# An attention and expert layer on one core: inverses of the softmax sums turned once for two heads, joined features scaled by VectorE

## The chip, the core and the metric

The kernel runs on one core of a Trainium2 chip (trn2). The metric is device time in microseconds (us) of one launch, inputs and outputs in device memory. Engines: TensorE (matmuls, PE in the profile; PEld are its weight loads), VectorE (DVE), ScalarE (ACT), GpSimd (POOL) and SyncE (SP, which here only issues DMAs). Each runs its own instructions in order and waits on semaphores. Matmuls write to PSUM, the small memory that VectorE and ScalarE read besides SBUF.

## The reference

```
x = layernorm(x + attention(x))          # x: 2048 tokens of 512 features, f32
x = layernorm(x + experts(x))            # shared part + 6 of 64 experts for each token

attention: q, k, v = x Wq + bq, x Wk + bk, x Wv + bv       # 8 heads of 64
           weights = softmax(q k^T / sqrt(8))              # over 2048 keys
           feats   = weights v                             # heads side by side: 512 features
           result  = feats Wo + bo
```

The softmax's division by the row's sum may be made before or after the product with v; the kernel makes it after.

## The kernel before

The launch has three stages: projections to q, k and v (to about 150 us), attention (to about 940 us), then the experts. The change is in attention and in the way from there to the experts.

**Attention.** 2048 queries are cut in eight chunks of 256, each with eight heads: 64 heads of 128x2 rows (two tiles of 128 queries). A head is four steps. Each engine has a loop over s, the step in which scores are made; r = s - 6 is the step in which the exponentials are turned, r - 1 the one of the product with v. In a step,

- TensorE turns eight 128x128 blocks of the exponentials (L1590), makes four score products of 512 columns (L1603), then eight products with v (L1628), the values and probabilities being split in a high and a low part;
- ScalarE copies the turned blocks (L963, the high part p_hi) and makes exponentials of the scores of three steps ago (L980), with the sum of each row;
- VectorE subtracts for the low part (L1303, p_lo: two halves in an even step, one in an odd one, the other half is GpSimd's L803), then reads the scores of this step, with the minimum of each row (L1328).

The turned blocks and the scores take three PSUM slots in turn: the score products of a step wait for p_lo of the step before (its slot), and the turning of a step for the minimum two steps back (wait_bank).

**The end of a head.** In the second step of a head (u = 1) VectorE adds the two half sums of each row (L1339) and takes the inverse (L1342, 128x2). In the fourth (u = 3), behind the product with v, TensorE turns the inverses, broadcast over 128 columns, into the bank misc (L1638), so that each query's inverse stands in all partitions of its column. ScalarE copies that to the tile scaled (L987). In the next step VectorE multiplies it by the head's features in pv_acc (L1311); this reading of pv_acc is called evacuation in this document. A DMA of SP brings the lower half of the partitions up (L651), GpSimd adds the two halves (L821), and for an odd head a second DMA puts the result in partitions 64 to 127 of feats (L657), so that a pair of heads fills 128 partitions.

**The end of a chunk.** Behind a chunk's last head the output product, residual, layernorm, choice of experts, ranking and the scatter of the rows run beside the next chunk's heads (chunk_end in each engine). Each engine's generator is called twice in each step and counts ticks from the step of the chunk's last evacuation, step 0. Work set for an even tick n comes at the end of step n / 2. Work for an odd tick n comes at the start of step (n + 1) / 2 on VectorE, and on TensorE in the middle of it, behind the score products. So out_project(0), tick 5, stands in the middle of step 3, and add_resid(0), tick 6, at the end of step 3. The two query tiles of a chunk are routed from tick P0 = 14 and P1 = 38. All small products of the chunk end use the bank misc, in the order in which TensorE's program has them: each waits until the last reader of misc is done (wait_misc). The last chunk's end (last_end) runs beside the experts' first products.

Of the kernel before, what the change touches and what calls it, by code (L numbers as in the profile page):

```python
# [7 lines left out]
F32 = mybir.dt.float32  # L8
# [28 lines left out]
def build(nc, x, x_t, Wq, bq, Wk, bk, Wv, bv, Wo, bo, w_gate, w_sup, w_sdown, w_up, w_down, out):  # L37
# [21 lines left out]
    with ctx:  # L59
        def sb(name, shape, dt=F32, stack=ctx):  # L60
            return stack.enter_context(nc.sbuf_tensor(name, shape, dt))
# [19 lines left out]
        code_row = sb("code_row", [P, NT, TOPK])  # L81
        zeros = sb("zeros", [P, ZW])
        weight_of = sb("weight_of", [P, NT, TOPK])
# [31 lines left out]
        row_sum = sb("row_sum", [P, 2, QT, 2], F32, att)  # L115
        row_inv = sb("row_inv", [P, QT], F32, att)

# [9 lines left out]
        bias_k = sb("bias_k", [P, KC], F32, pro)  # L127
        bias_q = sb("bias_q", [P, KC], F32, pro)
        pro.close()

# [13 lines left out]
        class Routing:  # L144
# [19 lines left out]
        routings[0].over_turned(x1_t)  # L164
        scat = [sb(f"scat{j}", [P, TOPK], U32, att) for j in range(2)]
        att.close()

# [52 lines left out]
        a_xhi, a_whi, a_khi, a_qhi, a_vhi = (sem(f"act_{n}") for n in ("x_hi", "w_hi", "k_hi", "q_hi", "v_hi"))  # L220
        a_exp, a_phi, a_copy, a_spread = (sem(f"act_{n}") for n in ("exp", "p_hi", "p_copy", "spread"))
        a_x1t, a_score = sem("act_x1_turned"), sem("act_score")
        a_suphi, a_rhi, a_uphi, a_gate, a_y = (sem(f"act_{n}") for n in ("sup_hi", "rows_hi", "up_hi", "gate", "y"))
        v_xlo, v_wlo, v_klo, v_qlo, v_vadd, v_vlo = (sem(f"dve_{n}") for n in (
            "x_lo", "w_lo", "k_lo", "q_lo", "v_add", "v_lo"))
        v_min, v_lo, v_sum, v_inv, v_scaled = (sem(f"dve_{n}") for n in ("min", "p_lo", "sum", "inverse", "scaled"))
        v_resid, v_norm = sem("dve_resid"), sem("dve_norm")
# [483 lines left out]
        def gpsimd(e):  # L711
# [43 lines left out]
            def chunk_end(c):  # L755
                to = ticks()
                yield from to(10)
                root(c, 0)
                yield from to(P0 + 1)
                root(c, 1)  # L760
                yield from to(P0 + 15)
                count(c, 0)
                yield from to(P1)
                e.wait_ge(v_route[0], K_ROUTE * c + 12)
                if c == 0:
                    e.wait_ge(d_zero, 16 * E)
                scatter(c, 0, 0)
                scatter(c, 0, 1)
                yield from to(P1 + 2)
                scatter(c, 0, 2)  # L770
                scatter(c, 0, 3)
                yield from to(P1 + 4)
                scatter(c, 0, 4)
                scatter(c, 0, 5)
                yield from to(P1 + 15)
# [87 lines left out]
        def scalar(e):  # L863
# [88 lines left out]
            for s in range(LAST + LAG + 2):  # L952
# [29 lines left out]
                side_step(jobs)  # L982
                if 0 <= r < LAST and u == 3:
                    e.wait_ge(p_spread, m + 1)
                    if m:
                        head_out(e, m - 1)
                    e.activation(scaled[:, :], misc[:, 0:QC], ACT.Copy).then_inc(a_spread, 1)  # L987

# [91 lines left out]
        def vector(e):  # L1080
# [161 lines left out]
            def route(c, j, clock, start):  # L1242
                for tick, part in ((6, score_experts), (8, choose), (10, mark), (12, mark_any), (15, pick_rank),
                                   (16, write_codes), (17, find_place), (19, find_slots), (21, sum_top), (23, share)):
                    yield from clock(start + tick)
                    part(c, j)

            def last_end(c):
                to = ticks()
                yield from to(after(-1, 1))  # L1250
                add_resid(c, 0)
# [18 lines left out]
            def chunk_end(c):  # L1270
                to = ticks()
                yield from to(6)
                add_resid(c, 0)
                yield from to(8)
                measure(c, 0)
                yield from to(10)
                add_resid(c, 1)
                yield from to(12)
                measure(c, 1)
# [13 lines left out]
            for s in range(LAST + LAG + 2):  # L1293
# [12 lines left out]
                if mv >= 0 and uv == STEPS - 1:  # L1306
                    e.wait_ge(a_spread, mv + 1)
                    e.wait_ge(p_pv, 4 * mv + 4)
                    if mv:
                        head_out(e, mv - 1)  # L1310
                    e.tensor_tensor(scaled[:, :], pv_acc[:, 0:QC], scaled[:, :], ALU.mult).then_inc(v_scaled, 1)  # L1311
                    if mv % H == H - 1 and mv // H < END:
                        jobs.append(chunk_end(mv // H))
                if s == LAST + 5:
                    e.wait_ge(a_suphi, 1)
# [19 lines left out]
                elif s == V_LATE + 1:  # L1335
                    low_v(NS - 1)
                if 0 <= r < LAST and u == 1:
                    e.wait_ge(a_exp, 4 * m + 4)
                    e.tensor_tensor(row_inv[:, :], row_sum[:, m % 2, :, 0], row_sum[:, m % 2, :, 1],  # L1339
                                    ALU.add).then_inc(v_sum, 1)  # L1340
                    e.wait_ge(v_sum, m + 1)
                    e.reciprocal(row_inv[:, :], row_inv[:, :]).then_inc(v_inv, 1)  # L1342
                side_step(jobs)
# [105 lines left out]
        def tensor(e):  # L1449
# [61 lines left out]
            def out_project(c, j):  # L1511
                e.wait_ge(d_wo, 16)
                head_out(e, c * H + H - 1)
                head_out(e, c * H + H - 2)
                wait_misc(reads_of(c, j))
# [23 lines left out]
            def rank(c, j):  # L1539
# [6 lines left out]
                reads_of(c, j).append((v_route[j], K_ROUTE * c + 8))  # L1546

            def last_end(c):
                to = ticks()
                yield from to(after(-1, 1))  # L1550
                out_project(c, 0)
# [12 lines left out]
            def chunk_end(c):  # L1564
                to = ticks()
                yield from to(5)
                out_project(c, 0)
                yield from to(9)
                out_project(c, 1)
                for j, start in ((0, P0), (1, P1)):  # L1570
# [3 lines left out]
                    gate_scores(c, j)  # L1574
                    yield from to(start + 14)
                    rank(c, j)
# [3 lines left out]
            for s in range(LAST + LAG + 2):  # L1580
# [13 lines left out]
                if s < LAST:  # L1594
# [11 lines left out]
                    if s < V_LATE:  # L1606
                        make_v(NS - V_LATE + s)
                side_step(jobs)
                rv = s - LAG - 1
# [23 lines left out]
                side_step(jobs)  # L1633
                if 0 <= r < LAST and u == 3:
                    e.wait_ge(v_inv, m + 1)
                    wait_misc()
                    for j in range(QT):
                        made = e.transpose(misc[:, j * P:(j + 1) * P], row_inv[:, j:j + 1].to_broadcast([P, P]),  # L1638
                                           ident[:, :])
                    made.then_inc(p_spread, 1)  # L1640
                    misc_read.append((a_spread, m + 1))

# [152 lines left out]
```

## Time and profile before

| | |
|---|---|
| time, median of 3 runs | 1293.19 us (1291.58 to 1297.32) |
| the profiled execution: time, span | 1291.94 us, 1290.2 us |
| TensorE: matmuls, weight loads | 1256.0 us, 1059.1 us |
| VectorE, ScalarE, GpSimd | 998.0, 919.6, 513.2 us |
| mean granted clock of TensorE | 0.996 |

The span goes from the first to the last instruction. Times of engines are busy times; matmuls are pipelined and their ends are modelled. In the timeline a row gives the start in us from the span's start, the duration, the engine, line and operation, what is written and read, and in brackets the idle time of the engine ahead of it.

### The profile page before, as it was taken

The page shows a single profiled execution, that of the slowest core. Times are in us where ns is not written, and L with a number is a line of the kernel's source. Part 1 is how long each engine was busy: PE and PEld are TensorE (multiplying, and loading weights), DVE is VectorE, ACT ScalarE, POOL GpSimd, SP SyncE. Part 2 cuts the span into 40 slices and gives each one's busy share as a digit, 9 for nine tenths or more (in the row PEclk, how much of TensorE's full clock was granted, in tenths as well). Part 3 has the DMA queues.
Part 4 walks back from the last instruction along what each step waited for, and adds up shares of the span by engine and source line. Part 5 has one row for each costly group of instructions (what it writes and reads, how often), then busy time and mean ns, then how long its engine had stood idle before and what let it go on. Part 6 is the DMA issues. An engine that isn't in the chain of part 4 may idle for free. (4 is left out here: it accounts for less than half of the span.)

```text
span 1290.2 us, 24164 instructions
## 1 busy us (share of the span) xinstructions
PE 1256.0 (97%) x8128; PEld 1059.1 (82%) x8128; DVE 998.0 (77%) x1891; ACT 919.6 (71%) x1643; POOL 513.2 (40%) x508
## 2 busy tenths in 40 slices
PE   7999999999999999999999999999988999999896
PEld 5888799889889889989989989989866877777642
DVE  5623688789889979979979979979866777776387
ACT  5521589778878878868868868878833877778343
POOL 0002223234524524524533533542543666666412
PEclk9999999999999999999999999999999999999998
DMA  8788466212424424333423433444567999997698
GB/s 280 257 285 292 152 189 228 71 42 85 146 66 138 147 68 139 125 90 109 147 81 104 152 90 91 154 134 124 173 258 289 389 387 386 371 354 257 238 425 335
DMA packets 90951, 253.14 MB, mean 196 GB/s; under 512 B 16824, under 2 KB 39480, under 8 KB 87504
## 3 DMA queue, kind: packets, MB, share of 16 engines
q1 hardware_dynamic: 70608, 196.78, 45.2%
q0 software_dynamic: 17920, 50.62, 10.2%
q10 hardware_dynamic: 2304, 4.20, 0.8%
q8 instruction: 69, 1.13, 0.4%
q14 instruction: 50, 0.41, 0.1%
HBM read 177.87 MB, written 134.91 MB: 242 GB/s over the span
## 5 line engine op out<-in xcount | busy, mean ns | idle before, releaser
L963 ACT ACTIVATE p_hi<-slot 128x512 fp32r<-128x512 f32 x512 | 278.5, 596 | 108.9 <-PE slot L1590 105.5
L803 POOL TENSOR_TENSOR p_lo<-prob,p_hi 128x512 fp32r<-128x512 f32 x128 | 166.2, 1298 | 441.6 <-ACT prob L965 441.4
L1603 PE MATMUL slot<-k_stack,q_stack 128*128 128x512 f32 x1024 | 300.2, 415 | 0.0
L980 ACT ACTIVATE prob<-prob,row_min 128x1024 f32<-128x1024 f32 x256 | 296.8, 1159 | 0.1
L1303 DVE TENSOR_TENSOR p_lo<-slot,p_hi 128x512 fp32r<-128x512 f32 x384 | 251.1, 682 | 53.0 <-ACT p_hi L963 51.2
L1590 PE MATMUL slot<-ident,prob 128*128 128x128 f32 x2048 | 265.8, 273 | 1.3 <-ACT prob L980 1.3
L1628 PE MATMUL pv_acc<-p_hi,v_pair 128*128 128x256 f32 x1024 | 263.0, 290 | 2.6 <-POOL p_lo L803 1.8
L1628 PE MATMUL pv_acc<-p_lo,v_pair 128*128 128x256 f32 x1024 | 253.7, 281 | 0.0
L1590 PEld LDWEIGHTS slot<-ident,prob 128*128 128x128 f32 x2048 | 229.4, 141 | 1.9 <-issue 1.7
L1628 PEld LDWEIGHTS pv_acc<-p_hi,v_pair 128*128 128x128 f32 x1024 | 192.6, 188 | 16.0 <-issue 5.6
L1628 PEld LDWEIGHTS pv_acc<-p_lo,v_pair 128*128 128x128 f32 x1024 | 192.8, 188 | 12.9 <-issue 3.3
L1603 PEld LDWEIGHTS slot<-k_stack,q_stack 128*128 128x128 f32 x1024 | 174.0, 190 | 23.4 <-issue 0.2
L845 POOL DMA_INDIRECT y_hbm<-y_out,row_at x128 | 141.9, 1109 | 87.6 <-ACT y_out L1020 54.4
L1328 DVE TENSOR_SCALAR_CACHE_REDUCE prob<-slot,row_min 128x1024 f32<-128x1024 f32 x128 | 163.1, 1275 | 0.3
L1328 DVE TENSOR_SCALAR_CACHE_REDUCE prob<-slot 128x1024 f32<-128x1024 f32 x128 | 155.4, 1214 | 0.0
L1357 DVE TENSOR_TENSOR rows_lo<-slot,rows_hi 128x1024 fp32r<-128x1024 f32 x69 | 84.3, 1224 | 56.8 <-ACT rows_hi L996 55.8
L1020 ACT ACTIVATE y_out<-slot 128x1024 f32<-128x1024 f32 x64 | 62.3, 1024 | 44.6 <-PE slot L1701 44.6
L751 POOL DMA_INDIRECT disp_hbm<-resid,scat x84 | 83.0, 988 | 21.7 <-issue 21.0
L1653 PEld LDWEIGHTS slot<-ident,rows_all 128*128 128x128 f32 x576 | 64.6, 143 | 28.8 <-issue 22.9
L1653 PE MATMUL slot<-ident,rows_all 128*128 128x128 f32 x576 | 76.6, 278 | 3.5 <-DMA rows_all<-disp_hbm 3.1
L996 ACT ACTIVATE rows_hi<-slot 128x1024 fp32r<-128x1024 f32 x69 | 70.5, 1025 | 13.1 <-PE slot L1653 13.1
L965 ACT ACTIVATE prob<-slot 128x512 f32<-128x512 f32 x128 | 77.4, 605 | 0.0
(194 smaller groups left out, 1971.2 us busy)
## 6 DMA issues: line engine op xcount, KB each, us to landing
disp_hbm<-zero_hbm SPq DMA_DIRECT2D x64, 518.0 KB, 6.5
rows_all<-disp_hbm SPq DMA_DIRECT2D x64, 518.0 KB, 14.3
y_hbm<-zero_hbm SPq DMA_DIRECT2D x48, 512.0 KB, 4.2
got<-y_hbm SPq DMA_DIRECT2D x15, 1536.0 KB, 19.1
q_stack<-q_hbm SPq DMA_DIRECT2D x128, 128.0 KB, 3.1
up_pair<-in_L_ffn_w_up SPq DMA_DIRECT2D x32, 512.0 KB, 11.1
down_w<-in_L_ffn_w_down SPq DMA_DIRECT2D x32, 256.0 KB, 13.5
q_hbm<-q_hi SPq DMA_DIRECT2D x8, 512.0 KB, 2.7
```

The lines of the kernel that those rows point to most:

```text
L751: e.indirect_dma_start(disp_hbm, bass.IndirectOffsetOnAxis(scat[j][:, k:k + 1], 0), sent_of_chunk(c, j), None, bounds_check=E * CAP - 1, o ...
L803: e.tensor_tensor(p_lo[1][:, 2:4, :], prob[:, m % 2, :, (4 * u + 2) * P:(4 * u + 4) * P], p_hi[1][:, 2:4, :].bitcast(F32), ALU.subtract).t ...
L845: e.indirect_dma_start(y_hbm, bass.IndirectOffsetOnAxis(row_at[:, 2 * g + t:2 * g + t + 1], 0), y_out[y][:, t, :], None, bounds_check=T * ...
L963: e.activation(p_hi[b][:, two, :], view[:, two, :], ACT.Copy).then_inc(a_phi, 1)
L980: e.activation(keys, keys, ACT.Exp, bias=row_min[:, me % 2, j, 1:2], scale=-1.0, accum_out=row_sum[:, me % 2, j, half:half + 1]).then_inc( ...
L1303: e.tensor_tensor(p_lo[b][:, two, :], view[:, two, :], p_hi[b][:, two, :].bitcast(F32), ALU.subtract).then_inc(v_lo, 1)
L1328: e.tensor_scalar(prob[:, ms % 2, j, half * HALF:(half + 1) * HALF], slot_of_take("scores", s)[:, :], -1.0 / SCALE, first, ALU.mult, ALU.m ...
L1357: e.tensor_tensor(rows_lo[f % LEAD][:, :, :], slot_of_take("flip", f)[:, :].rearrange("p (k q) -> p k q", k=KC), rows_hi[f % LEAD][:, :, : ...
L1590: made = e.transpose(view[:, t, j * P:(j + 1) * P], prob[:, m % 2, j, (4 * u + t) * P:(4 * u + t + 1) * P], ident[:, :])
L1603: made = e.matmul(slot[:, n * BANK:(n + 1) * BANK], qs[:, part, j * P:(j + 1) * P], k_stack[:, ms % H, keys], start=part == 0, stop=part == 1)
L1628: made = e.matmul(pv_acc[:, 0:QC], v_pair[:, kt, mv % H, :], src[:, t, :], start=kt == 0 and part == 0, stop=kt == NT - 1 and part == 1)
L1653: made = e.transpose(view[:, k, t, :], rows[rows_of_item(f)][:, t, k * P:(k + 1) * P], ident[:, :])
```

## The change

The sums go to a tile of their own, row_total, and the inverse is written 64 times side by side for each row: row_inv becomes 128 x 2 x 128, with one head of a pair in columns 0 to 63 and the other in 64 to 127. It is made at u = 2 instead of u = 1. TensorE turns it once for a pair (spread, two transposes for two heads instead of four): partitions 0 to 63 of misc then hold one head's inverses, 64 to 127 the other's. ScalarE's copy goes. The evacuation becomes a plain copy of pv_acc to scaled. The joined features of a pair are multiplied by misc in place (weigh), in step 3 of every second head, and the output product waits for that. In the chunk's end the output products come two ticks later, the residual's sums and moments one or two, and the ranking of the second tile and what follows it two. For the last pair spread and weigh stand in last_end. The tile zeros moves to another place in SBUF.

```diff
-        row_inv = sb("row_inv", [P, QT], F32, att)
+        row_total = sb("row_total", [P, QT], F32, att)
+        row_inv = sb("row_inv", [P, QT, 2 * D], F32, att)
...
 # ScalarE
-                if 0 <= r < LAST and u == 3:
-                    e.wait_ge(p_spread, m + 1)
-                    if m:
-                        head_out(e, m - 1)
-                    e.activation(scaled[:, :], misc[:, 0:QC], ACT.Copy).then_inc(a_spread, 1)
...
 # VectorE
-                for tick, part in ((6, score_experts), ... (12, mark_any), (15, pick_rank),
-                                   (16, write_codes), (17, find_place), (19, find_slots), (21, sum_top), (23, share)):
+                for tick, part in ((6, score_experts), ... (12, mark_any), (15 + 2 * j, pick_rank),
+                                   (16 + 2 * j, write_codes), (17 + 2 * j, find_place), (19 + 2 * j, find_slots),
+                                   (21 + 2 * j, sum_top), (23 + 2 * j, share)):
...
+            def weigh(pair):
+                e.wait_ge(g_join, 2 * pair + 2)
+                e.wait_ge(d_feats, 16 * (pair + 1))
+                e.wait_ge(p_spread, pair + 1)
+                e.tensor_tensor(feats[:, pair % (H // 2), :], feats[:, pair % (H // 2), :], misc[:, 0:QC],
+                                ALU.mult).then_inc(v_feats, 1)
...
             def chunk_end(c):
-                yield from to(6)
+                yield from to(8)
                 add_resid(c, 0)
-                yield from to(8)
+                yield from to(9)
                 measure(c, 0)
-                yield from to(10)
+                yield from to(12)
                 add_resid(c, 1)
-                yield from to(12)
+                yield from to(13)
                 measure(c, 1)
...
-                    e.wait_ge(a_spread, mv + 1)
                     e.wait_ge(p_pv, 4 * mv + 4)
                     if mv:
                         head_out(e, mv - 1)
-                    e.tensor_tensor(scaled[:, :], pv_acc[:, 0:QC], scaled[:, :], ALU.mult).then_inc(v_scaled, 1)
+                    e.tensor_copy(scaled[:, :], pv_acc[:, 0:QC]).then_inc(v_scaled, 1)
...
+                if r >= 10 and r % 8 == 3:
+                    weigh(r // 8 - 1)
...
-                if 0 <= r < LAST and u == 1:
+                if 0 <= r < LAST and u == 2:
                     e.wait_ge(a_exp, 4 * m + 4)
-                    e.tensor_tensor(row_inv[:, :], row_sum[:, m % 2, :, 0], row_sum[:, m % 2, :, 1],
+                    if m:
+                        e.wait_ge(v_inv, m)
+                    e.tensor_tensor(row_total[:, :], row_sum[:, m % 2, :, 0], row_sum[:, m % 2, :, 1],
                                     ALU.add).then_inc(v_sum, 1)
                     e.wait_ge(v_sum, m + 1)
-                    e.reciprocal(row_inv[:, :], row_inv[:, :]).then_inc(v_inv, 1)
+                    if m >= 2:
+                        e.wait_ge(p_spread, m // 2)
+                    e.reciprocal(row_inv[:, :, m % 2 * D:(m % 2 + 1) * D],
+                                 row_total[:, :].unsqueeze(2).to_broadcast([P, QT, D])).then_inc(v_inv, 1)
...
 # TensorE
             def out_project(c, j):
-                head_out(e, c * H + H - 1)
-                head_out(e, c * H + H - 2)
+                e.wait_ge(v_feats, (c + 1) * H // 2)
...
+            def spread(pair):
+                e.wait_ge(v_inv, 2 * pair + 2)
+                wait_misc()
+                for j in range(QT):
+                    made = e.transpose(misc[:, j * P:(j + 1) * P], row_inv[:, j, :], ident[:, :])
+                made.then_inc(p_spread, 1)
+                misc_read.append((v_feats, pair + 1))
...
             def chunk_end(c):
-                yield from to(5)
+                yield from to(7)
                 out_project(c, 0)
-                yield from to(9)
+                yield from to(11)
                 out_project(c, 1)
...
-                    yield from to(start + 14)
+                    yield from to(start + 14 + 2 * j)
                     rank(c, j)
...
+                if r >= 10 and r % 8 == 2:
+                    spread(r // 8 - 1)
...
-                if 0 <= r < LAST and u == 3:
-                    e.wait_ge(v_inv, m + 1)
-                    wait_misc()
-                    for j in range(QT):
-                        made = e.transpose(misc[:, j * P:(j + 1) * P], row_inv[:, j:j + 1].to_broadcast([P, P]),
-                                           ident[:, :])
-                    made.then_inc(p_spread, 1)
-                    misc_read.append((a_spread, m + 1))
```

GpSimd's count of the second tile moves from tick P1 + 15 to P1 + 17.

## Rows read from the trace of the kernel before

**Rows 1.** The page's header.

```profile
span 1290.2 us, 24164 instructions
```

**Rows 2.** Timeline of TensorE's weight loads (PEld) in a plain head.

```profile
208.87 0.90 PEld L1590 LDWEIGHTS slot<-ident,prob 128*128 128x128 f32 x8
209.73 0.77 PEld L1603 LDWEIGHTS slot<-k_stack,q_stack 128*128 128x128 f32 x4
...
211.63 0.90 PEld L1590 LDWEIGHTS slot<-ident,prob 128*128 128x128 f32 x8
...
217.14 0.23 PEld L1638 LDWEIGHTS misc<-ident,row_inv 128*128 128x128 f32 x2
217.34 0.91 PEld L1590 LDWEIGHTS slot<-ident,prob 128*128 128x128 f32 x8
```

**Rows 3.** Windows between evacuations: length, busy PE, PEld, DVE, ACT, POOL; sum: eight heads.

```profile
209.22:220.45 11.23, 11.23 (x85) 10.52 (x84) 9.30 (x17) 10.29 (x21) 3.30 (x3) 1.00 0.69 220
...
484.46:495.79 11.33, 11.33 (x87) 10.57 (x85) 11.30 (x22) 10.10 (x19) 3.52 (x4) 1.00 0.27 75
...
519.54:531.15 11.61, 11.56 (x87) 10.63 (x86) 11.31 (x22) 10.11 (x19) 3.53 (x4) 1.00 0.37 104
...
sum 100.08, PE 100.03 PEld 89.91 DVE 88.14 ACT 82.09 POOL 42.18; mean PE 12.50 PEld 11.24 DVE 11.02 ACT 10.26 POOL 5.27
```

**Rows 4.** Timeline of VectorE in the plain head of rows 2.

```profile
213.06 1.29 DVE L1303 TENSOR_TENSOR p_lo<-slot,p_hi 128x512 fp32r<-128x512 f32 x2
```

**Rows 5.** Groups by line and form: count, busy us, mean ns of one, idle before.

```profile
L1339 DVE TENSOR_TENSOR row_inv<-row_sum 128x2 f32<-128x2 f32 x64 | 28.8, 451 | 0.0
...
L1342 DVE RECIPROCAL row_inv<-row_inv 128x2 f32<-128x2 f32 x64 | 10.6, 166 | 2.2
...
L1148 DVE TENSOR_TENSOR resid<-misc,resid 128x512 f32<-128x512 f32 x14 | 9.7, 692 | 16.3 <-PE misc L1517 16.3
...
L1169 DVE RECIPROCAL score<-score 128x64 f32<-128x64 f32 x15 | 8.3, 553 | 0.5
```

**Rows 6.** Timeline of VectorE in steps 4 and 5 of a chunk's end.

```profile
457.25 0.42 DVE L1311 TENSOR_TENSOR scaled<-pv_acc,scaled 128x256 f32<-128x256 f32 x1 [0.40 <-issue]
...
458.79 0.69 DVE L1152 BATCH_NORM_STATS2 moments<-resid 128x6 f32<-128x512 f32 x1
...
459.80 0.68 DVE L1303 TENSOR_TENSOR p_lo<-slot,p_hi 128x512 fp32r<-128x512 f32 x1
```

**Rows 7.** Second DMA of an odd head (timeline of SP), and landing times of all.

```profile
224.58 0.50 SPq L657 DMA_DIRECT2D feats<-moved  x1
...
DMA to landing us min/median/max: 1.9/2.2/4.4
```

**Rows 8.** Timeline of VectorE in steps 12 to 27 of that chunk's end.

```profile
482.78 1.29 DVE L1303 TENSOR_TENSOR p_lo<-slot,p_hi 128x512 fp32r<-128x512 f32 x2 [0.24 <-ACT p_hi L963]
484.46 0.42 DVE L1311 TENSOR_TENSOR scaled<-pv_acc,scaled 128x256 f32<-128x256 f32 x1 [0.39 <-issue]
...
492.23 0.69 DVE L1303 TENSOR_TENSOR p_lo<-slot,p_hi 128x512 fp32r<-128x512 f32 x1
...
504.45 0.55 DVE L1161 TENSOR_SCALAR resid<-resid,moments 128x512 f32<-128x512 f32 x1
...
517.87 1.29 DVE L1303 TENSOR_TENSOR p_lo<-slot,p_hi 128x512 fp32r<-128x512 f32 x2 [0.22 <-ACT p_hi L963]
519.54 0.42 DVE L1311 TENSOR_TENSOR scaled<-pv_acc,scaled 128x256 f32<-128x256 f32 x1 [0.39 <-issue]
...
527.67 0.68 DVE L1303 TENSOR_TENSOR p_lo<-slot,p_hi 128x512 fp32r<-128x512 f32 x1
```

**Rows 9.** Timeline of TensorE's weight loads in steps 16 and 20.

```profile
493.56 0.77 PEld L1603 LDWEIGHTS slot<-k_stack,q_stack 128*128 128x128 f32 x4
...
505.59 0.59 PEld L1526 LDWEIGHTS misc<-ident,resid 128*128 128x128 f32 x4
```

More of the change, by code:

```diff
@@ L81, in build @@
         code_row = sb("code_row", [P, NT, TOPK])
-        zeros = sb("zeros", [P, ZW])
         weight_of = sb("weight_of", [P, NT, TOPK])
@@ L128, in build @@
         bias_q = sb("bias_q", [P, KC], F32, pro)
+        zeros = sb("zeros", [P, ZW], F32, pro)
         pro.close()
@@ L220, in build @@
         a_xhi, a_whi, a_khi, a_qhi, a_vhi = (sem(f"act_{n}") for n in ("x_hi", "w_hi", "k_hi", "q_hi", "v_hi"))
-        a_exp, a_phi, a_copy, a_spread = (sem(f"act_{n}") for n in ("exp", "p_hi", "p_copy", "spread"))
+        a_exp, a_phi, a_copy = (sem(f"act_{n}") for n in ("exp", "p_hi", "p_copy"))
         a_x1t, a_score = sem("act_x1_turned"), sem("act_score")
@@ L225, in build @@
             "x_lo", "w_lo", "k_lo", "q_lo", "v_add", "v_lo"))
-        v_min, v_lo, v_sum, v_inv, v_scaled = (sem(f"dve_{n}") for n in ("min", "p_lo", "sum", "inverse", "scaled"))
+        v_min, v_lo, v_sum, v_inv, v_scaled, v_feats = (sem(f"dve_{n}") for n in (
+            "min", "p_lo", "sum", "inverse", "evacuated", "feats"))
         v_resid, v_norm = sem("dve_resid"), sem("dve_norm")
@@ L774, in chunk_end @@
                 scatter(c, 0, 5)
-                yield from to(P1 + 15)
+                yield from to(P1 + 17)
                 count(c, 1)
@@ L1242, in route @@
             def route(c, j, clock, start):
-                for tick, part in ((6, score_experts), (8, choose), (10, mark), (12, mark_any), (15, pick_rank),
-                                   (16, write_codes), (17, find_place), (19, find_slots), (21, sum_top), (23, share)):
+                for tick, part in ((6, score_experts), (8, choose), (10, mark), (12, mark_any), (15 + 2 * j, pick_rank),
+                                   (16 + 2 * j, write_codes), (17 + 2 * j, find_place), (19 + 2 * j, find_slots),
+                                   (21 + 2 * j, sum_top), (23 + 2 * j, share)):
                     yield from clock(start + tick)
                     part(c, j)
+            def weigh(pair):
[4 more added lines that the diff above has]
+                                ALU.mult).then_inc(v_feats, 1)
             def last_end(c):
                 to = ticks()
+                yield from to(after(-1, 0))
+                weigh(NCH * H // 2 - 1)
                 yield from to(after(-1, 1))
@@ L1546, in rank @@
                 reads_of(c, j).append((v_route[j], K_ROUTE * c + 8))
+            def spread(pair):
[5 more added lines that the diff above has]
+                misc_read.append((v_feats, pair + 1))
             def last_end(c):
                 to = ticks()
+                yield from to(after(-1, 0))
+                spread(NCH * H // 2 - 1)
                 yield from to(after(-1, 1))
```

## Prediction

> **What bounds the kernel now.** I read the page's header first [rows 1], then TensorE's weight loads in the timeline (a matmul's end in the trace is modelled, a load's start is not), then the windows head by head, then VectorE's timeline around each place where the chunk end puts work. A plain head is four steps of TensorE, each eight turnings, four score products, eight value products, with no gap: turnings start 2.76 us apart, the score products .86 behind them, and the two transposes of the inverses push the next step back by .20 [rows 2]. So a plain head is 4 x 2.755 + .20 = 11.2 us, and the windows show just that; The eight heads of a later chunk take 100.08 us, of which it is busy 100.03; what makes them longer than 8 x 11.2 = 90 is its own products for the chunk end [rows 3]. Attention runs at TensorE's floor. Every microsecond taken from TensorE there is gained, and every wait put into its queue is lost.
>
> VectorE has 9.3 of 11.23 us busy in a plain head, but 11.30 of 11.33 and 11.31 of 11.61 in the two heads in which a tile is routed [rows 3]. Over a chunk it has 88.1 of 100.1: room in sum, none in those heads.
>
> How late may VectorE be? By the order of the PSUM slots the score products of a step wait for the p_lo of the step before, the turning for the minimum two steps back. A p_lo that nothing holds starts 1.43 after its turning (211.63 and 213.06 [rows 2, 4]), and it is wanted one step (2.755) plus .86, 3.62 in all, after it.
>
> **TensorE's gain.** 64 pairs of transposes become 32. Each costs .20 [rows 2], so 32 x .20 = 6.4 us go; the last of the 32 stands in the stage behind attention. This is the whole gain that can be had, since nothing else of the change takes work from the engine that sets the end. ScalarE's copy goes 64 times; it never held TensorE (no idle [rows 3]), so I count it as nothing; if it did hide something, the bound is the .05 of idle per chunk.
>
> **VectorE's cost.** The sum stays. The reciprocal grows from 128x2 to 128x128. Rows have 166 ns for 128x2 and 553 for 128x64 [rows 5], so (553 - 166) / 62 = 6.24 ns for each further element and 553 + 64 x 6.24 = 952 ns. Bounds: not under .55 (twice the elements), not over 2 x .553 = 1.11. I take .95, on the line through the two. With the sum, a head has a block of 1.06 us (.15 + .87, the next instruction starting some .08 before the end) where the two took .45 + .17 with their wait [rows 5]; net .52 to .79, taken as .67. The rows go by 6.2 ns an element; by the page the sum below would be some 3 us higher.
>
> The evacuation is a copy instead of a product of the same 128x256, .42 [rows 6]. I take no change; it can't gain more than .42 a head and would be hidden in a plain head in any case. The Trainium skill (same page, "Walkthrough: the 8-slice pipeline in each mode") gives the two-port mode, twice the rate for a copy, to SBUF sources only, and this one reads PSUM; no row of before has such a copy.
>
> The new product is one of 128x256 for two heads: .42, of which .34 before the next can start. It waits for the joined features, and what stands behind it on VectorE is that step's minimum and all routing. In a plain head it comes 7.6 us after the odd head's evacuation (two steps, a p_lo, and the 1.06 block). The DMA of the upper features is issued 4.1 after the evacuation that ended a window at 220.45, and takes 2.2 to land by the median [rows 7]: 6.3, so 1.3 to spare. No cost, except where a landing takes the longest 4.4 us, .9 once. The output product of step 4 now waits for the new product of step 3, which is done at 2.9 of that step and wanted in the middle of the next, 1.5 later. The transposes wait for inverses that are a head old.
>
> In plain heads all of this is hidden: the block starts at step 2's minimum, p_lo of step 3 begins 1 us late, and has 1.5 to spare (3.62 - 1.43 - .68). Added to 9.3 busy, 10.3 stand against 11.0. The cover goes where the chunk end adds work. Four places, in steps from the chunk's last evacuation:
>
> *Step 5.* The residual's sum moves from the end of step 3 to the end of step 4, just ahead of the moments, and the output product that follows moves from step 5 to step 6, so that step 5 no longer has it as cover. Evacuation to moments takes 1.54, moments to p_lo 1.01, p_lo .68 [rows 6], the moved sum .73 (.69 [rows 5] and its wait). Evacuation starts .36 after the next turning (208.87, and 209.22, where the window opens [rows 2, 3]). .36 + 1.54 + .73 + 1.01 + .68 + .06 = 4.38 against 2.755 + .86 = 3.62: TensorE stalls .77.
>
> *Step 15.* The block of step 10 (1.06) and a new product (.34) come ahead of the evacuation of step 12, against idle of .24 and .39 before it [rows 8]: it starts about .7 late. p_lo of step 15 ended at 492.92 and was wanted at 493.56 [rows 8, 9]: .64, less the .20 by which TensorE comes earlier, .44 of room. .7 + .67 - .44: stall .93.
>
> *Step 20.* From that p_lo (492.23) to the end of the second tile's normalization is 12.77; with .6 for the block and .34 for the product it is 13.71. TensorE goes from its score products (.73 after p_lo's start) to the turning of that tile in 505.59 - 493.56 = 12.03 [rows 8, 9]: due at 12.76. Stall .95.
>
> *Step 27.* The second tile's ranking now stands one step later and takes the bank from the new product, which reads it. So TensorE waits at the end of step 27 for VectorE. p_lo of that step came 8.13 after the evacuation (519.54 to 527.67 [rows 8]); less .47 for the rank's product that moves on, plus .67, less up to .3 of a wait that ranking had: about 8.1, then .60 and .42: 9.1. TensorE gets there 3 x 2.755 + .20 - .36 = 8.1 after the evacuation, and the evacuation itself comes some .45 late (1.06 less .22 and .39 of idle [rows 8], as in step 12). Stall 1.45. Moving the ranking relieves the head but makes this wait.
>
> Sum: .77 + .93 + .95 + 1.45 = 4.1 a chunk; seven chunks 28.7; the last has its step 27 when no scores are left, less 1.45: 27.3. Less 6.4: +20.9. The tail behind attention waits for one more product of .42 ahead of the last output products, under a shared product of TensorE; at most .4, taken as 0. The profiled execution took 1291.94 (span 1290.2, 1.7 around it [rows 1]), so 1312.8; the median of the runs is 1.25 higher: 1314.
>
> **Rivals.**
> 1. All of it is hidden: only the 6.4 counts, 1293.2 - 6.4 = 1286.8. It needs a reciprocal near .55 and p_lo to be wanted later than I think. For it: 88.1 + 8 x 1.0 = 96 of VectorE still fits under 99 in sum. Against: two heads have no idle at all. This is the other side; it decides where the four stalls together are under .9 a chunk. Chance .07.
> 2. The buffers even out all but step 5, whose stall is order and not load: 7 x .77 - 6.4 = -1, 1292. A variant without slack between heads: the two full heads exceed TensorE by .85 and .45, 7 x 1.3 - 6.4 = +3, 1296. Chance .17 for the two.
> 3. Stalls where I foresee them and somewhat smaller or larger. With a reciprocal of .55 they are about .77, .15, .5 and .9: 7 x 2.3 - .9 - 6.4 = +9, 1302. With 1.11 they are 4.75: +25, 1318. This is the forecast, 1314; chance .68 for 1300 to 1320.
> 4. The joined features come later than the product: each of 32 waits pushes VectorE by up to a microsecond, of which the full heads pass on another 1 to 2 a chunk: 1321 to 1328. For it: 1.3 us of room only. Chance .08.
>
> **How the numbers follow.** The likeliest is 1314. About half a per cent, 6.5 us, is what can be told from no change. Faster by more than that needs more than the whole gain: .04. Within it are rivals 1 and 2: .20. The rest, .76, is slower. The range reaches from rival 2 (1292) to the end of rival 4 (1328); the slower case alone is 1301 to 1328.
>
> **What would show it.** Reciprocal rows of .9 to 1.0 us; weight loads of the inverses 64 instead of 128; plain heads of 11.0 and 11.2 in turn; TensorE idle in step 5, 15, 20 and 27 of each chunk, ended by p_lo, the normalization and the new product, and a chunk of about 103.3 (100.1 - .8 + 4.1) instead of 100.1. I am wrong if those heads show no idle of TensorE, if the product on joined features waits for a DMA, or if chunks stay at 100 or below.

## The result and the profile after

The changed kernel takes 1331.76 us (median; 1330.79 to 1333.44) beside 1293.44 of the kernel before (1290.9 to 1297.32): ratio 1.0298, 95% interval 1.0283 to 1.0312. It is 3% slower. The direction was forecast; the loss is 38 us where 21 were forecast, and the time lies above the range's end of 1328.

The page's header, to set beside [rows 1]:

```profile
span 1329.7 us, 24049 instructions
```

The windows between evacuations, two plain heads in the first chunk and then three of the eight heads of a later one, as in [rows 3]: length, busy PE, PEld, DVE, ACT, POOL, granted clock, DMA share, GB/s.

```profile
208.38:219.39 11.01, 11.01 (x82) 10.30 (x81) 9.85 (x17) 9.83 (x18) 3.28 (x3) 1.00 0.70 225
219.39:230.61 11.22, 11.22 (x84) 10.48 (x83) 10.27 (x18) 9.83 (x18) 3.27 (x3) 1.00 0.63 200
...
572.76:588.39 15.63, 15.12 (x94) 12.24 (x93) 14.03 (x27) 10.19 (x19) 5.77 (x6) 1.00 0.25 72
...
612.93:626.90 13.97, 11.87 (x84) 10.36 (x83) 13.35 (x26) 10.55 (x19) 6.62 (x7) 1.00 0.38 121
...
639.26:651.42 12.16, 11.10 (x82) 10.15 (x81) 11.77 (x22) 9.97 (x18) 3.82 (x4) 1.00 0.34 97
...
sum 105.53, PE 100.33 PEld 89.00 DVE 96.10 ACT 80.36 POOL 42.88; mean PE 12.54 PEld 11.13 DVE 12.01 ACT 10.04 POOL 5.36
```

Where [rows 3] had TensorE idle for .05 us in eight heads, it now idles 105.53 - 100.33 = 5.2, at a granted clock of 1.00 throughout, and VectorE is busy for 8.0 us more (96.10 against 88.14). The 5.2 is too little by some 1.5 a chunk, as the modelled ends of the matmuls cover a part of each stall: for the same products the last run with ScalarE's copy, below, has TensorE busy for 98.82 instead of 100.33. The gaps stand in few heads; the plain ones have none. The weight loads of the inverses fell from 128 to 64, as forecast. Groups of VectorE by form (count, busy us, mean ns of one, idle before):

```profile
L1355 DVE RECIPROCAL row_inv<-row_total 128x128 f32<-128x128 f32 x64 | 61.0, 954 | 2.2
L1318 DVE COPY scaled<-pv_acc 128x256 f32<-128x256 f32 x64 | 26.8, 419 | 40.6 <-PE pv_acc L1654 40.6
L1230 DVE TENSOR_SCALAR top<-top,small 128x6 f32<-128x6 f32 x15 | 20.1, 1341 | 0.0
L1251 DVE TENSOR_TENSOR feats<-feats,misc 128x256 f32<-128x256 f32 x32 | 13.1, 408 | 0.3 <-issue 0.3
...
L1350 DVE TENSOR_TENSOR row_total<-row_sum 128x2 f32<-128x2 f32 x64 | 9.9, 154 | 0.0
L1219 DVE TENSOR_TENSOR scat<-small 128x6 uint32<-128x6 f32 x15 | 9.5, 633 | 0.5
```

The three large ones are as priced: reciprocal .954, evacuation .419, weigh .408 with .3 us of idle before all 32 together. Two were on no list: the share of the chosen experts (L1230) and the scatter's slots (L1219) work on 128x6 elements and take 1.34 and .63 us, where in the kernel before the same two operations had means of .23 and .17.

Who waits (us in total, times, longest):

```profile
PE slot L1627 <- DVE p_lo L1311: 16.9, 29, 1.0
...
PEld misc L1539 <- DVE resid L1158: 8.9, 7, 1.3
...
POOL disp_hbm L753 <- DVE scat L1219: 8.5, 7, 2.1
...
PE misc L1557 <- DVE feats L1251: 7.6, 7, 1.2
PE pv_acc L1654 <- POOL p_lo L805: 7.5, 7, 1.5
```

The first, second and fourth are waits of the forecast: score products for p_lo, the turning of the second tile for its normalization, the ranking for the weigh. The last was not: seven times, once in each chunk, TensorE's value products wait for GpSimd. And GpSimd itself (third) now waits for slots.

TensorE's places, by its weight loads (start, duration, engine and line, idle before). I number a stall by TensorE's step: the score products that wait for p_lo of step 5 stand in step 6. The steps here are 0, 6, 16, 18, 20 (two lines) and 27 of that chunk end:

```profile
557.34 0.19 PEld L1654 LDWEIGHTS pv_acc<-p_hi,v_pair 128*128 128x128 f32 x1 [1.18 <-issue]
...
576.83 0.76 PEld L1627 LDWEIGHTS slot<-k_stack,q_stack 128*128 128x128 f32 x4 [0.72 <-issue]
...
610.26 0.76 PEld L1627 LDWEIGHTS slot<-k_stack,q_stack 128*128 128x128 f32 x4 [0.76 <-issue]
...
616.62 0.76 PEld L1627 LDWEIGHTS slot<-k_stack,q_stack 128*128 128x128 f32 x4 [0.81 <-issue]
...
623.18 0.76 PEld L1627 LDWEIGHTS slot<-k_stack,q_stack 128*128 128x128 f32 x4 [0.81 <-issue]
625.25 0.42 PEld L1539 LDWEIGHTS misc<-ident,resid 128*128 128x128 f32 x4 [1.31 <-DVE resid L1158]
...
648.28 0.10 PEld L1557 LDWEIGHTS misc<-picked,before 128*128 128x128 bf16 x1 [1.24 <-issue]
```

VectorE just ahead of the stalls of steps 18 and 20, and then GpSimd at the same places and at step 0:

```profile
614.74 1.17 DVE L1219 TENSOR_TENSOR scat<-small 128x6 uint32<-128x6 f32 x1
615.83 0.68 DVE L1311 TENSOR_TENSOR p_lo<-slot,p_hi 128x512 fp32r<-128x512 f32 x1
...
621.27 1.20 DVE L1230 TENSOR_SCALAR top<-top,small 128x6 f32<-128x6 f32 x1
622.39 0.68 DVE L1311 TENSOR_TENSOR p_lo<-slot,p_hi 128x512 fp32r<-128x512 f32 x1
```

```profile
551.07 0.99 POOL L753 DMA_INDIRECT disp_hbm<-resid,scat  x1 [1.08 <-DVE scat L1219]
...
554.94 0.98 POOL L753 DMA_INDIRECT disp_hbm<-resid,scat  x1 [0.31 <-issue]
555.93 1.30 POOL L805 TENSOR_TENSOR p_lo<-prob,p_hi 128x512 fp32r<-128x512 f32 x1
...
614.60 1.29 POOL L805 TENSOR_TENSOR p_lo<-prob,p_hi 128x512 fp32r<-128x512 f32 x1 [4.74 <-ACT prob L967]
...
621.16 1.29 POOL L805 TENSOR_TENSOR p_lo<-prob,p_hi 128x512 fp32r<-128x512 f32 x1 [4.60 <-ACT prob L967]
```

Read the two together. The slots start at 614.74 and end at 615.91; GpSimd's low half runs from 614.60 to 615.89. The share starts at 621.27 and ends at 622.47; the low half runs from 621.16 to 622.45. Each small instruction lasts until GpSimd's ends, though in the program neither waits for that low half, and p_lo, which TensorE waits for, stands right behind it. Of the 16 rows of L1219 in the launch 7 are over .3 us, of those of L1230 14, and each of these 21 ends within .06 us of the end of a GpSimd instruction. Seven of the shares, those of 1.7 us, begin under a scatter and last through the low half behind it. At step 0, four scatters (551.07 to 555.92) stand ahead of GpSimd's low half of step 31, which ends at 557.23; TensorE goes on at 557.34.

Two theories came out of this. **A**: VectorE's load makes the loss, .95 us a head where it had .17. **B**: a third or more of it comes from meetings with GpSimd: small instructions that last until GpSimd's end, and GpSimd's own queue.

### The profile page after: what moved, and what is told of

It reads as the page before. It is cut to its first block and busy times, and to the rows that moved or that the text cites. A ratio compares the mean times of both kernels' runs of the same rounds, so it can differ in the third digit from the quotient of the medians.

```text
span 1329.7 us, 24049 instructions
## 1 busy us (share of the span) xinstructions
PE 1259.5 (95%) x8064; PEld 1053.0 (79%) x8064; DVE 1060.6 (80%) x1923; ACT 906.0 (68%) x1579; POOL 517.6 (39%) x508
## 3 DMA queue, kind: packets, MB, share of 16 engines
q8 instruction: 68, 1.11, 0.3%
## 5 line engine op out<-in xcount | busy, mean ns | idle before, releaser
L805 POOL TENSOR_TENSOR p_lo<-prob,p_hi 128x512 fp32r<-128x512 f32 x128 | 169.8, 1326 | 441.6 <-ACT prob L967 366.6
L1654 PE MATMUL pv_acc<-p_hi,v_pair 128*128 128x256 f32 x1024 | 265.7, 293 | 8.4 <-POOL p_lo L805 7.5
```

The costliest lines, as they stand in the source:

```text
L805: e.tensor_tensor(p_lo[1][:, 2:4, :], prob[:, m % 2, :, (4 * u + 2) * P:(4 * u + 4) * P], p_hi[1][:, 2:4, :].bitcast(F32), ALU.subtract).t ...
L1654: made = e.matmul(pv_acc[:, 0:QC], v_pair[:, kt, mv % H, :], src[:, t, :], start=kt == 0 and part == 0, stop=kt == NT - 1 and part == 1)
```

## The experiments

All were timed beside the kernel before on one chip in each group; ratios are to that kernel, with 95% intervals. "Chunk" is the time from a chunk's last evacuation to the next chunk's. In [rows 3] it is 100.08 us; the others of the kernel before are 99.7 to 100.0, and the last 97.5.

**1. The reciprocal made small again.** VectorE inverts 128x2, and ScalarE's copy widens it to 128x128; all else as in the changed kernel.

```diff
 # VectorE
-                    e.reciprocal(row_inv[:, :, m % 2 * D:(m % 2 + 1) * D],
-                                 row_total[:, :].unsqueeze(2).to_broadcast([P, QT, D])).then_inc(v_inv, 1)
+                    e.reciprocal(row_total[:, :], row_total[:, :]).then_inc(v_inv, 1)
 # ScalarE
+                if 0 <= r < LAST and u == 3:
+                    e.wait_ge(v_inv, m + 1)
+                    if m >= 2:
+                        e.wait_ge(p_spread, m // 2)
+                    e.activation(row_inv[:, :, m % 2 * D:(m % 2 + 1) * D],
+                                 row_total[:, :].unsqueeze(2).to_broadcast([P, QT, D]), ACT.Copy).then_inc(a_wide, 1)
```

> The changed kernel with the inverse made 128x2 by VectorE, as before the change, and written 64 times side by side by ScalarE (a copy of 128x128). Theory A (all of the loss is VectorE's load, of which the wide reciprocal of 954 ns is the largest part, .79 us for each head): nearly all goes, 1290 to 1298 us. Theory B (a third or more of the loss is GpSimd's: small VectorE instructions that end only when a GpSimd instruction ends, and a scatter that waits one step longer and holds GpSimd's half of p_lo): the stall at step 5 (.7 a chunk) and that at step 31 (1.3 a chunk) stay, 1300 to 1310 us.

1297.18 us, ratio 1.0046 (1.0029 to 1.0063): in the range of A; that of B missed. Its groups by form, the widening and the share:

```profile
L989 ACT ACTIVATE row_inv<-row_total 128x128 f32<-128x128 f32 x64 | 20.3, 316 | 0.0
...
L1236 DVE TENSOR_SCALAR top<-top,small 128x6 f32<-128x6 f32 x15 | 4.3, 286 | 0.0
```

Most of the loss goes, and with it the stalls of steps 16, 18, 20 and most of 27. But the share falls from 1.34 to .29 us, though nothing about it was changed: VectorE runs earlier, and in 14 of 15 rows (.21 to .23 us) the instruction no longer meets a low half of GpSimd. So this run does not tell A from B at steps 18 and 20. The stalls of step 6 (.74) and step 0 (1.2) stay.

**2. One small thing moved at a time**, with the wide reciprocal. (a) The moments of the first tile and their root one tick later, behind p_lo of step 5; (b) the first tile's slots and both tiles' shares one tick later; (c) the second tile's scatters two ticks later.

```diff
 # (a)
-                yield from to(9)
+                yield from to(10)
                 measure(c, 0)
 # (b)
-    (19 + 2 * j, find_slots), (21 + 2 * j, sum_top), (23 + 2 * j, share)
+    (20 + j, find_slots), (21 + 2 * j, sum_top), (24 + 2 * j, share)
 # (c)
-                    yield from to(P1 + (20 if c < END - 1 else 48) + k)
+                    yield from to(P1 + (22 if c < END - 1 else 48) + k)
```

(a):

> The changed kernel with the moments of a chunk's first tile one tick later, at the end of step 5 behind p_lo and the minimum instead of ahead of them (and GpSimd's root one tick later). Both theories: the wait of the score products of step 6 for p_lo of step 5, .68 us a chunk in the trace, goes: 7 x .68 = 4.8 us, 1327. If TensorE loses the same time a little later, no change.

(b):

> The changed kernel with the first tile's slots and both tiles' shares a half step later or so (ticks 19 and 23 become 20 and 24), so that they no longer start while GpSimd's p_lo runs; the same instructions, the same load. Theory A: no change (within 2 us). Theory B: the slots' last instruction takes .17 instead of 1.17 us and the shares .23 instead of 1.2 to 1.7, and of the stalls at steps 18 and 20 (.77 and about 2 us a chunk) 1 to 1.7 go: 7 to 12 us less, 1320 to 1325.

(c):

> The changed kernel with GpSimd's scatter of the second tile two ticks later, as the slots it waits for already are. Theory A: no change. Theory B: GpSimd's p_lo of step 31 no longer stands behind four scatters that wait for the slots, TensorE's wait for it (1.28 us a chunk in the trace) goes: 7 x 1.28 = 9 us less, 1323. If only two of the four stand ahead of it then and they still take too long, about half of that.

(a) 1327.01 us, 1.0274 (1.0257 to 1.0291); the stall of step 6 is gone, chunk 104.82. (b) 1327.04, 1.0281 (1.0264 to 1.0298), chunk 105.0. (c) 1327.48, 1.0281 (1.0264 to 1.0298), chunk 104.96; 1.2 at step 0 became .6 at step 2. (a) came out as expected. (b) gained more than A allowed and less than B's 7 to 12 us; (c) gained about half of B's 9: only two scatters stand ahead of the low half of step 31 now, but two more and the residual's bias hold up the one of step 1.

In (b) the slots fell to .17 us and the stall of step 18 went, the one of step 20 fell from 1.9 to .7. But the second tile's share came to stand under two GpSimd instructions, the residual's bias and a low half. Group, VectorE, GpSimd of (b):

```profile
L1219 DVE TENSOR_TENSOR scat<-small 128x6 uint32<-128x6 f32 x15 | 2.5, 167 | 0.5
```

```profile
557.01 2.60 DVE L1230 TENSOR_SCALAR top<-top,small 128x6 f32<-128x6 f32 x1
...
557.03 1.31 POOL L739 TENSOR_TENSOR resid<-resid,bo_all 128x512 f32<-128x512 f32 x1
558.28 1.28 POOL L805 TENSOR_TENSOR p_lo<-prob,p_hi 128x512 fp32r<-128x512 f32 x1
```

A multiplication of 128x6 by a column took 2.60 us, from 557.01 to 559.61; GpSimd's two ended at 559.56. Step 2 then stalled 1.5. So a move by one tick takes a meeting away and can make another; single moves cannot show the split.

**3. All of them moved, and the price of the reciprocal alone.** The changed kernel again; a kernel with the moments as in (a) and slots and shares as below, wide reciprocal; the same with ScalarE's copy of run 1; and the kernel before with an added reciprocal into a tile that nobody reads.

```diff
-    (17 + 2 * j, find_place), (19 + 2 * j, find_slots), (21 + 2 * j, sum_top), (23 + 2 * j, share)
+    (17 + j, find_place), (20 - j, find_slots), (21, sum_top), (24 - j, share)
 # the kernel before, last run of this group
                     e.reciprocal(row_inv[:, :], row_inv[:, :]).then_inc(v_inv, 1)
+                    e.reciprocal(row_wide[:, :, :],
+                                 row_sum[:, m % 2, :, 0].unsqueeze(2).to_broadcast([P, QT, 64]))
```

> The changed kernel as it stands, for a baseline beside the next three: both theories 1.028 to 1.031 of before, a chunk of 105.5 us.

> The wide reciprocal, 0.95 us of VectorE in every head, is kept; only small instructions move: the moments of tile 0 one tick later, tile 0's slots and shares one tick later (clear of GpSimd's low halves), tile 1's slots and shares back at their old ticks. Theory A (VectorE's load makes the loss, so that a stall taken away returns elsewhere, as it did in the two runs before): above 1318 us, a chunk of 104 or more. Theory B (about half of the loss is where short instructions meet GpSimd, and GpSimd's late scatters): the stalls of steps 0, 6, 18 and half of that of step 20 go, 3.9 us of a chunk, which leaves a chunk of 101.7 us and 1302 to 1308 us, ratio about 1.009; what stays is 0.8 at step 16, 0.7 at step 20 and 1.4 at step 27.

> The same moves, and the inverse of 128x2 on VectorE, widened by a copy on ScalarE. Both theories: no stall over 0.3 us is left in the chunk, so the gain of the 32 spreads that are gone shows at last: a chunk of 98.8 to 99.2 us, 1283 to 1288 us, faster than before by 0.4 to 0.7%. Rival: ScalarE's 0.32 us in each head shows on TensorE's path at other steps, and the time stays within 0.3% of before.

> The kernel before with one added instruction in each head, a reciprocal of 128x128 into a tile that nobody reads, in the step after its own 128x2 reciprocal's place; nothing else of the change. Theory A: as VectorE's load alone explains the loss, at least 25 us (the 39 us lost plus 6 gained, less what the weigh and the moved residuals cost): 1317 us or more. Theory B: the load without the moved slots, residuals and spreads costs less than half of that, 1300 to 1312 us.

The changed kernel again: 1332.26 us, 1.0307 (1.0288 to 1.0326), chunk 105.56. All moved, wide: 1322.64, 1.0236 (1.0218 to 1.0253), in the range of A; B missed. All moved, copy: 1293.95, 1.0009 (.9998 to 1.0020), where both expected the floor. In both, step 30 now lost 1.5, and in the wide one step 0 still lost 1.4. The copy run at that place, VectorE and GpSimd:

```profile
631.86 1.26 DVE L1219 TENSOR_SCALAR small<-small 128x6 f32<-128x6 f32 x1
...
633.72 0.68 DVE L1317 TENSOR_TENSOR p_lo<-slot,p_hi 128x512 fp32r<-128x512 f32 x1
```

```profile
631.81 1.28 POOL L805 TENSOR_TENSOR p_lo<-prob,p_hi 128x512 fp32r<-128x512 f32 x1 [4.15 <-DMA moved<-scaled]
```

Here L1219 is the comparison with the capacity, the first step of the slots; it ends at 633.12 and GpSimd's low half at 633.09. The same fault, in another instruction, .05 us behind the other engine's start. It is worth the whole of the edit's gain: the chunk is 100.35.

The added reciprocal: 1311.48 us, 1.0146 (1.0127 to 1.0166). It stands directly behind the 128x2 reciprocal, in a head's second step (the expectation puts it a step later), and its result isn't used.

```profile
L1344 DVE RECIPROCAL row_wide<-row_sum 128x128 f32<-128x128 f32 x64 | 59.7, 932 | 0.0
```

B gave 1300 to 1312 for it, A 1317 or more: the load alone, in the old order, costs under half of the loss. A falls as the whole cause, and with it what the first of these runs seemed to say.

**4. Clear of GpSimd.** The second tile's slots at tick P1 + 20, its share at P1 + 24, as the first tile's; with the copy, with the wide reciprocal, and with the copy and the weigh ahead of p_lo in its step.

```diff
-    (20 - j, find_slots), (21, sum_top), (24 - j, share)
+    (20, find_slots), (21, sum_top), (24, share)
 # third run only: weigh(r // 8 - 1) for r % 8 == 3 ahead of p_lo's loop instead of behind the evacuation
```

> As the run with all moves and ScalarE's copy, but tile 1's slots one tick later and its shares where tile 0's are in their half step. In that run step 30 lost 1.5 us because L1219 of tile 1 lasted 1.26 us under a low half of GpSimd (631.81 to 633.09). If the port is the cause: L1219 back to about 0.17 us, step 30 at 2.75, a chunk of 98.8 us, so 7 x 1.5 = 10.7 us off 1294: 1282 to 1286 us, faster than before by 0.6 to 0.8%. Rival (VectorE is late there for its queue): step 30 or the step after it still loses over 1 us and the time stays within 0.3% of before.

> The same moves with the wide reciprocal kept. Only stalls of VectorE's own load should be left: 0.8 at step 16, 0.7 at step 20, 1.4 at step 27, with 0.7 at step 0 perhaps gone too: a chunk of 101.7 to 102.3 us and 1303 to 1309 us, about 1.01 of before. That would put 3.3 to 3.9 us of a chunk's loss down to the meetings with GpSimd, its scatters and the moved moments, and 2.9 to 3.5 us to the load. If instead the load makes nearly all of the loss: a new stall, 1318 us or more.

> The first of these three, and the weigh ahead of the low half in its step: the 0.24 us at step 27 goes, at no cost elsewhere: 98.6 us a chunk, 1 to 2 us less than the first. Rival: the low half comes 0.4 us later in 4 steps of a chunk and the value products wait: 1 to 10 us more than the first.

1292.38 us, .9998 (.9989 to 1.0007); 1311.38, 1.0142 (1.0127 to 1.0158); 1291.84, .9992 (.9983 to 1.0001). The meeting was the cause at step 30: the step takes 2.75 us again, the comparison .17 (median). But all three totals missed their ranges (the wide one lies between those of A and B): slots a tick later are scatters a tick later, and step 0 lost its 1.2 again. GpSimd of the first run:

```profile
637.08 0.99 POOL L753 DMA_INDIRECT disp_hbm<-resid,scat  x1 [1.08 <-DVE small L1231]
...
640.94 0.97 POOL L753 DMA_INDIRECT disp_hbm<-resid,scat  x1 [0.31 <-issue]
641.93 1.29 POOL L805 TENSOR_TENSOR p_lo<-prob,p_hi 128x512 fp32r<-128x512 f32 x1
```

Four scatters stand in a row, and the low half starts without idle time behind them. The weigh ahead of p_lo takes the .1 of step 27, .07 a chunk: too little to tell in the time of a launch.

**5. The scatters apart.** Three pairs two steps apart instead of one, so that one pair stands ahead of the low half of step 31; with the copy (and the weigh first), and with the wide reciprocal.

```diff
-                    yield from to(P1 + (20 if c < END - 1 else 48) + k)
+                    yield from to(P1 + (20 if c < END - 1 else 48) + 2 * k)
```

> As the run with the weigh first, but the three pairs of tile 1's scatters stand two steps apart instead of one, so that only one pair is ahead of GpSimd's low half of step 31. If the 1.2 us of step 0 is that queue: it goes, no step of the chunk is over its floor by 0.3 us, a chunk of 98.7 to 98.9 us and 1281 to 1286 us, ratio 0.991 to 0.995. Rival: the pair that moved stands ahead of the low half of step 1 with the residual's bias, and step 2 loses 0.6 us or more (as where the scatters came later as a whole): 1287 us or more.

> The same scatters with the wide reciprocal (as the run with slots at 20, wide). Theory B: step 0's 1.2 us goes and 16, 20 and 27 stay at 0.8, 0.7 and 1.4: a chunk of 101.6 us, 1302 to 1305 us, ratio about 1.0075; the load's own stalls are then 2.9 us of a chunk, under half of the 6.8. Theory A: VectorE's late instructions find something else to hold up: 1308 us or more.

With the copy 1284.28 us, ratio .9933 (.9918 to .9948): .7% faster than the kernel before, clear of the noise, and as expected. With the wide reciprocal 1305.66, 1.0094 (1.0077 to 1.0111), .7 above what B gave, its chunk as B had it. Windows of the copy run, two heads in which a tile is routed, and the sum; then of the wide run:

```profile
592.38:604.10 11.72, 11.72 (x88) 10.80 (x87) 11.11 (x27) 10.28 (x20) 5.30 (x5) 1.00 0.37 110
...
616.01:627.35 11.34, 11.34 (x86) 10.52 (x85) 11.00 (x21) 9.98 (x19) 3.54 (x4) 1.00 0.38 106
...
sum 98.82, PE 98.82 PEld 88.74 DVE 88.22 ACT 80.43 POOL 42.34; mean PE 12.35 PEld 11.09 DVE 11.03 ACT 10.05 POOL 5.29
```

```profile
601.33:613.22 11.89, 11.40 (x84) 10.29 (x82) 11.29 (x26) 10.44 (x19) 5.71 (x6) 1.00 0.38 122
...
625.58:637.75 12.17, 11.11 (x82) 10.16 (x81) 11.77 (x23) 9.97 (x18) 3.82 (x4) 1.00 0.33 98
...
sum 101.55, PE 99.47 PEld 88.84 DVE 92.00 ACT 80.12 POOL 42.88; mean PE 12.43 PEld 11.11 DVE 11.50 ACT 10.02 POOL 5.36
```

98.82 is TensorE's floor with the change: no idle in eight heads.

**The account.** Stalls of a chunk by TensorE's step, worked out from the starts of its weight loads (medians of six chunks, over the floor of the last copy run):

| step: what TensorE waits for | forecast | changed kernel | run 1 (small reciprocal) | run 5, wide |
|---|---|---|---|---|
| 0: GpSimd's low half of step 31 | none | 1.2 | 1.2 | 0 |
| 6: p_lo of step 5 | .77 | .74 | .74 | 0 |
| 16: p_lo of step 15 | .93 | .77 | 0 | .77 |
| 18: p_lo of step 17 | none | .84 | 0 | 0 |
| 20: p_lo of step 19, then the normalization | .95 | 1.9 | 0 | .7 |
| 27: the weigh | 1.45 | 1.27 | .1 | 1.27 |
| sum | 4.1 | 6.7 | 2.0 | 2.7 |

And in seven chunks, between the first chunk's last evacuation and the eighth's: before 696.6 us, changed 735.3, run 1 701.5, run 5 wide 708.7, run 5 copy 688.8. The change thus costs 735.3 - 688.8 = 46.5 over its floor. With the timing mended and the wide reciprocal kept, 708.7 - 688.8 = 19.9 of it is left; with the reciprocal made small and the timing kept, 701.5 - 688.8 = 12.7. The other 13.9 needs both: VectorE must be late for its small instructions to meet GpSimd's (step 18, and 1.2 of step 20). So neither theory holds alone.

One stall stands in the sixth chunk only, 1.2 us at step 14, in the changed kernel and in run 5 wide; it is in the 46.5 and the 19.9. It is one more meeting. VectorE and GpSimd of the changed kernel in the fifth chunk, then in the sixth:

```profile
708.17 0.55 DVE L1181 TENSOR_TENSOR x_t<-iota_e,small 128x384 f32<-128x384 f32 x1
...
708.23 1.64 POOL L805 TENSOR_TENSOR p_lo<-prob,p_hi 128x512 fp32r<-128x512 f32 x1 [4.22 <-ACT prob L967]
```

```profile
814.02 1.49 DVE L1181 TENSOR_TENSOR x_t<-iota_e,small 128x384 f32<-128x384 f32 x1
...
813.80 1.29 POOL L805 TENSOR_TENSOR p_lo<-prob,p_hi 128x512 fp32r<-128x512 f32 x1 [4.22 <-ACT prob L967]
```

Where VectorE's comparison starts first, by .06 us, it takes .55 and GpSimd's low half 1.64; where the low half starts first, by .22, it takes 1.29 and the comparison 1.49. The one that comes second pays.

## Why the prediction was wrong

- **TensorE's gain**: there, and larger than forecast. In run 5 its floor falls by 7.8 us in seven chunks, where 28 x .20 = 5.6 were worked out for these (6.4 for the launch). Two plain heads take 11.01 + 11.22 instead of 2 x 11.23, .23 less for a pair, which makes 6.4 of the 7.8; the rest was not tried. So 6.4 was not "the whole gain that can be had".
- **The prices**: reciprocal .95 forecast and .954 measured, so the line through two rows held. The estimate of 1.07 from the repeat count in the Trainium skill (VectorE: DVE Perf Modes, where it stands under "Walkthrough: the 8-slice pipeline in each mode") was above it. The others: evacuation .42 and .419, a copy from PSUM no faster than a product; weigh .42 and .408, and it waited for no DMA (rival 4 falls). ScalarE's copy was worth nothing on the path: put back wider, .316 us in each head, it leaves TensorE no idle.
- **Plain heads**: 11.0 and 11.2 in turn were forecast, no idle; the windows have 11.01 and 11.22, busy throughout.
- **Stalls of steps 6, 16 and 27**: place and cause right, .74, .77 and 1.27 for .77, .93 and 1.45. Runs 1 and 2a show the causes: 6 is the order of the moments, 16 and 27 the reciprocal.
- **The step that failed** is the sentence "Four places, in steps from the chunk's last evacuation" with its sum of 4.1 a chunk; 6.7 were there. Step 20 was sized .95 and measured 1.9 (the load's part is .7, as run 5 wide shows), and two places were on no list: step 18 (.84) and step 0 (1.2). Behind it stand two assumptions that no sentence of it examined. The first: an instruction of VectorE that comes later keeps its duration. Slots and share, .17 and .23 us, became .63 and 1.34 in the mean, since they now met GpSimd's low halves. The second: GpSimd has room, so that moved slots cost nothing there. Its scatters waited for the slots and held up the low half of step 31, on which TensorE's value products wait.
- **The row that said so.** The .45 of L1339 [rows 5] was taken as the sum "with their wait": the prediction reckoned .15 for the sum itself and did not ask what the other .3 waited for. The changed kernel makes the same sum in .154 (L1350). Of the 64 rows of L1339 in the kernel before, the 55 over .25 us all end with a GpSimd instruction. One of them, from VectorE and GpSimd of the kernel before:

```profile
167.68 0.73 DVE L1339 TENSOR_TENSOR row_inv<-row_sum 128x2 f32<-128x2 f32 x1
```

```profile
167.65 0.74 POOL L821 TENSOR_TENSOR feats<-scaled,moved 64x256 f32<-64x256 f32 x1
```

168.41 and 168.39. A mean of .451 for two elements in each partition, beside .166 for the reciprocal of the same tile, was the sign, and each meeting could be seen there. It harmed nothing in that kernel, where TensorE was idle for .05 us in eight heads.

Rivals 1 and 2 fall: nothing evened the stalls out. The forecast itself (3) had 4.75 a chunk as its worst, with a reciprocal of 1.11; 6.7 came with one of .95.

## What to carry to other kernels

When an edit makes VectorE late, list not only what stands behind it but what its small instructions will stand beside: sums of two SBUF tiles, and products or comparisons from SBUF to SBUF, last until a GpSimd instruction under way has ended, and .2 us becomes 1.2 or 2.6. Who comes first can hang on less than .1 us, as at L1181. Look in the profile of before for small forms whose mean is a multiple of their minimum. And when a step moves, follow it through each queue that it feeds: here slots, scatters, a low half of GpSimd, and so TensorE.

## What the runs showed of the hardware

VectorE's small instruction is held until GpSimd's ends in two forms: adding two SBUF tiles (L1339 of the kernel before and L1219 of the changed one: 55 and 7 rows), and a multiplication or comparison of an SBUF tile into SBUF (L1230, and L1219 of the copy kernels). A larger comparison of two SBUF tiles (L1181) shows the order: second, it took 1.49 us instead of .55; first, it made the low half take 1.53 to 1.64 instead of 1.29. Two other forms are not held: the reciprocal of 128x128 overlapped a low half of GpSimd 21 times and no row of it is over .97 us, and the weigh, which reads one side from PSUM, 24 times at no more than .43. Beside GpSimd's scatters, the sum of a row (L1350) overlapped 7 times and stayed short. The multiplication did not: in run 5 wide six of its rows take .42 to .43 us and end with a scatter.

The Trainium skill (SBUF — State Buffer, "SBUF: two separate sides") has this rule: VectorE and GpSimd share a pair of ports as an exclusive lock, "for the whole instruction", which on VectorE's side concerns a two-port performance mode or two SBUF inputs. The trace agrees: the small held forms end within .06 us of GpSimd's, and the weigh, with one SBUF and one PSUM input, is never held (.42 us at most).

The normalization (L1158) has a mean of .748 us where the kernel before had .561 for it. Little of step 20's stall is due to that: in the changed kernel the second tile's takes .73 us, begun under a scatter, and .54 in run 5 wide, so .2 of the 1.9 at most.

What stays open is the rest of the small gain at the floor beyond the two transposes.
